# A causal linear-attention layer with a gated feed-forward: the states' matmuls ahead of the norms', and five queues put in another order

## The chip, the cores and the metric

One core of a Trainium2 chip runs the whole program. The metric is the device time of one execution in microseconds (us); of several runs the median is given. Less is better.

## What is computed

```python
x = L0_attn_X                        # 16 batches x 512 rows x 128
xn = layernorm(x)
q, k, v = xn @ Wq.T, xn @ Wk.T, xn @ Wv.T          # 16 heads of 64
q, k = q / max_row(norm(q)), k / max_row(norm(k))  # one maximum for each batch and head
num = cumsum(v) + q @ cumsum(k outer v)            # causal, along the rows
den = arange(1, n + 1) + q . cumsum(k)
s = (num / den) @ Wo.T + bo
g = silu((silu(xn @ Wg.T) * (xn @ Wu.T)) @ Wd.T)   # hidden 384, integer weights / 127
return x + s * g
```

## The kernel before

Everything runs in f16 products of split numbers: a tensor is kept as a rounded part (_hi) and the rest (_lo), and each product is three matmuls (split_product, L582: hi x hi, hi x lo, lo x hi). The rounding is ScalarE's (an ACTIVATE of 128 x 512), the rest is a subtraction on VectorE where the source lies in PSUM, on GpSimd where it lies in SBUF.

The heads go in pairs. The loop runs over 16 batches (b) and in each over eight pairs (t = 0 to 7), u = 8b + t; each engine has its own written-out body for one pair, and semaphores tie the five together. The order within a body is fixed by hand, so an instruction that waits holds up all that stand behind it on its engine. A body works on three pairs at once: it projects and normalises pair n = u + 2, makes the scores of pair u + 1, and attends for pair u. A layer norm for the batch after, the feed-forward, and the output stage of the batch before are spread over the eight bodies: ln_moments and ln_rstd_of at t = 0, ln_apply and rows_lo at 1, sum_xn at 2, turn_mixed at 3, sum_values at 4 and 6, ffn_gate at 1, 3, 5, ffn_up at 2, 4, 6, ffn_down at 7.

TensorE's body (L822): values (v of the next half batch, bank b_s), project_qk(n) (banks b_q and b_k, which want q_lo and k_lo of the pair before), then three matmuls of the feed-forward, at t = 0 three of project_out in their place, at t = 7 the nine of ffn_down; the wait for k_sq and norms(n) (L629: f32 matmuls that sum the squares over the 64 rows of a head, 32 columns of the array each, bank b_n); the wait for o_ready and states(u) (L646: 18 matmuls of k_tok with v, 64 columns of the array each); project_out(u - 3) (bank b_y; not here at t = 0); spread_norms(n) (L641: wants norm_cols, which VectorE makes from the norms); scores(u + 1) (L660); sums_before, attend_before (want state_lo), and attend_own for head 0 and head 1 (L690: each wants its w_lo).

The normalising loop of a pair: norms on TensorE, reduce_norms on VectorE (L1187: a maximum over 256 columns, then norm_cols), spread_norms on TensorE, norms_of_heads on VectorE (L1194: norm_sq, norm_prod), invert_norms on GpSimd (L446: the power -1/2), scale_k on ScalarE (L940: k_hi), split_k on VectorE (L1210: k_lo), and then the next pair's K projection may write b_k.

VectorE's body: normalise(u - 1) (L1178: o), batch work, v_lo, layer-norm work, reduce_norms(n), split_q(n), split_state(u), norms_of_heads(n), make_weights of both heads (L1168: the mask), in the very first pair wo_t and scale_output (five instructions), split_k(n). ScalarE's: v_hi, squares of q and k, q_hi, w_hi of head 1, state_hi, o_hi, batch work, k_hi, w_hi of head 0 for the next pair. GpSimd's: split_weights (w_lo) of head 0, at t = 0 ln_rstd_of and scale_gate (gate_up), split_weights of head 1, invert_norms(n), batch work, outputs_lo (o_lo). SyncE issues the DMA transposes of k (turn_keys), of o (turn_outputs) and of the normalised rows, and the loads and stores.

At the end the last pair's o is turned on TensorE (L912) and not by a DMA, behind project_out(PAIRS - 2), which wants the DMA of o_lo of the pair before; then the last project_out, mix (L1219), turn_mixed, add_residual and one store of 256 KB follow one upon the other.

## Time and profile before

| | us |
|---|---|
| median of 3 runs | 976.52 (973.27 to 977.78) |
| the profiled execution's own time | 975.64 |
| its span, first to last instruction | 973.8 |
| TensorE busy (share of the span) | 931.0 (96%) |
| its weight loads | 590.4 (61%) |
| VectorE busy | 811.2 (83%) |
| ScalarE busy | 726.9 (75%) |
| GpSimd busy | 635.0 (65%) |
| mean granted TensorE clock | 0.989 |

Matmuls are pipelined: a row's duration holds the array's depth too, so two rows that follow one another without a wait start closer together than the duration says. In TensorE's rows I therefore read starts, in the other engines' rows start and duration. The page's waits are an engine's idle time ahead of an instruction and what ended it; in them GpSimd's wait for w_hi (211.8 us in total) and ScalarE's for norm_inv (115.4 us) lead, and idle time of an engine on which nobody waits costs nothing. The chain that ended last is TensorE's for 63% of the span and GpSimd's for 13%.

### The profile page before, as it was taken

Reading aid. Unit: us, or ns where it says so; the run is one execution under the profiler, and the core shown is the slowest. Engines: PE = TensorE matmul, PEld = TensorE weight load, DVE = VectorE, ACT = ScalarE, POOL = GpSimd, SP = SyncE. Lnnn points to the kernel's source line nnn. Section 1 sums busy time; section 2 is a strip of 40 time slices with the busy share of each in tenths; the row PEclk is TensorE's granted clock in tenths of the full one; section 3 lists DMA queues with packets and bytes.
Section 4 is the critical chain, followed back from the end, with each engine's and each line's share of the span. In section 5 each row is a group of like instructions: output and inputs, shape, how many; then the busy total and the mean of one; then the engine's idle time right before and its main releaser. Section 6 shows DMA issues by size and latency. Waiting matters only on the chain.

```text
span 973.8 us, 38487 instructions
## 1 busy us (share of the span) xinstructions
PE 931.0 (96%) x15063; PEld 590.4 (61%) x15063; DVE 811.2 (83%) x1949; ACT 726.9 (75%) x1348; POOL 635.0 (65%) x668
## 2 busy tenths in 40 slices
PE   4799999999999999999999999999999999999996
PEld 1356666666666666566666665666666666656663
DVE  6787988878888888888888898888888888798783
ACT  5487777777777787777877777777777778777772
POOL 6376756757666666766666676675766666676664
PEclk9899999999999999999999999999999999999998
DMA  4035353453535344443554525344343534534443
GB/s 143 18 64 84 62 110 68 86 90 71 103 66 107 67 84 94 65 109 66 86 91 72 106 59 103 74 86 91 71 101 68 111 65 78 97 69 97 68 84 64
DMA packets 288820, 80.20 MB, mean 82 GB/s; under 512 B 262016, under 2 KB 288256, under 8 KB 288640
## 3 DMA queue, kind: packets, MB, share of 16 engines
q1 hardware_dynamic: 288640, 77.73, 41.9%
q8 instruction: 121, 1.98, 0.9%
q14 instruction: 59, 0.48, 0.2%
HBM read 11.08 MB, written 4.19 MB: 16 GB/s over the span
## 4 chain that ended last, share of the span: by engine, by line
PE 63%; POOL 13%; issue 12%; DVE 8%; ACT 3%; DMA 1%; POOLq 0%; DVEq 0%; ACTq 0%
PE b_o L694 7%; PE b_s L668 7%; POOL w_lo L457 7%; PE b_o L653 6%; PE b_n L637 6%; PE b_s L584 4%; PE b_s L586 4%; PE b_s L585 4%; PE b_y L584 3%; PE b_k L584 2%; PE b_o L687 2%; PE b_k L585 2%; PE b_k L586 2%; PE b_y L586 2%; PE b_y L585 2%
## 5 line engine op out<-in xcount | busy, mean ns | idle before, releaser
L457 POOL TENSOR_TENSOR w_lo<-weights,w_hi 128x512 f16<-128x512 f32 x256 | 296.1, 1157 | 217.1 <-ACT w_hi L958 211.8
L1172 DVE SCALAR_TENSOR_TENSOR weights<-b_s,causal 128x512 f32<-128x512 f32 x256 | 164.8, 685 | 38.0 <-PE b_s L668 37.7
L945 ACT ACTIVATE k_hi<-b_k,norm_inv 128x512 f16<-128x512 f32 x127 | 87.4, 688 | 114.0 <-POOL norm_inv L450 114.0
L958 ACT ACTIVATE w_hi<-weights 128x512 f16<-128x512 f32 x256 | 160.8, 629 | 2.6 <-DVE weights L1172 1.6
L463 POOL TENSOR_TENSOR o_lo<-o,o_hi 128x512 f16<-128x512 f32 x127 | 147.3, 1160 | 1.0 <-ACT o_hi L971 1.0
L694 PE MATMUL b_o<-v_hi,w_hi 128*128 128x66 f16 x1024 | 114.7, 194 | 3.6 <-POOL w_lo L457 3.6
L450 POOL TENSOR_TENSOR norm_inv<-norm_prod,minus_half 128x1 f32<-128x1 f32 x128 | 69.2, 541 | 73.7 <-DVE norm_prod L1201 68.6
L694 PE MATMUL b_o<-v_lo,w_hi 128*128 128x66 f16 x1024 | 113.6, 193 | 0.0
L694 PE MATMUL b_o<-v_hi,w_lo 128*128 128x66 f16 x1024 | 113.0, 193 | 0.0
L951 ACT ACTIVATE v_hi<-b_s 128x512 f16<-128x512 f32 x128 | 76.3, 596 | 47.0 <-PE b_s L586 46.9
L1189 DVE TENSOR_REDUCE b_n<-b_n 128x1 f32<-128x256 f32 x128 | 55.3, 432 | 63.7 <-PE b_n L637 62.8
L653 PEld LDWEIGHTS b_o<-v_hi,k_tok 128*64 128x64 f16 x1536 | 72.8, 109 | 54.5 <-issue 53.4
L694 PEld LDWEIGHTS b_o<-v_hi,w_hi 128*128 128x128 f16 x1024 | 92.6, 97 | 15.1 <-issue 4.9
L1212 DVE SCALAR_TENSOR_TENSOR k_lo<-b_k,norm_inv,k_hi 128x512 f16<-128x512 f32 x127 | 94.4, 743 | 3.5 <-ACT k_hi L945 3.3
L694 PEld LDWEIGHTS b_o<-v_lo,w_hi 128*128 128x128 f16 x1024 | 94.2, 97 | 3.7
L668 PE MATMUL b_s<-q_hi,k_hi 64*128 64x128 f16 x1024 | 93.7, 219 | 0.7 <-DVE v_lo L1162 0.7
L694 PEld LDWEIGHTS b_o<-v_hi,w_lo 128*128 128x128 f16 x1024 | 94.3, 97 | 0.0
L1207 DVE SCALAR_TENSOR_TENSOR q_lo<-b_q,head_scale,q_hi 128x512 f16<-128x512 f32 x127 | 94.2, 742 | 0.0
L653 PE MATMUL b_o<-v_hi,k_tok 128*64 128x198 f16 (+2 forms) x1536 | 91.9, 225 | 1.3 <-issue 0.6
L668 PE MATMUL b_s<-q_lo,k_hi 64*128 64x128 f16 x1024 | 92.4, 216 | 0.0
L668 PE MATMUL b_s<-q_hi,k_lo 64*128 64x128 f16 x1024 | 92.4, 216 | 0.0
L1184 DVE TENSOR_TENSOR o<-b_o,rden 128x512 f32<-128x512 f32 x128 | 88.5, 692 | 4.4
(255 smaller groups left out, 2927.9 us busy)
## 6 DMA issues: line engine op xcount, KB each, us to landing
x_in<-X SPq DMA_DIRECT2D x16, 256.0 KB, 3.4
x_res<-X SPq DMA_DIRECT2D x16, 256.0 KB, 3.4
out<-out_sb SPq DMA_DIRECT2D x16, 256.0 KB, 2.6
k_tok<-k_hi SPq DMA_TRANSPOSE x128, 2.4
k_tok<-k_lo SPq DMA_TRANSPOSE x128, 3.0
oT_hi<-o_hi SPq DMA_TRANSPOSE x127, 3.0
oT_lo<-o_lo SPq DMA_TRANSPOSE x127, 2.4
wv<-WvT SPq DMA_DIRECT2D x1, 512.0 KB, 3.9
```

What stands on the lines that cost most here:

```text
L457: pool.tensor_tensor(w_lo[:, h], weights[:, h], w_hi[:, h], ALU.subtract).then_inc(w_lo_ready[h], 1)
L463: pool.tensor_tensor(o_lo[:, u % 2], o[:, u % 2], o_hi[:, u % 2], ALU.subtract)\
L584: pe.matmul(out_ps, s_hi, m_hi, start=start, stop=False, skip_group_check=True)
L653: mm = pe.matmul(st_ps[h * DH:(h + 1) * DH, j:3], k_tok[:, u % 2, k_part, j, h * DH:(h + 1) * DH], moving.to_broadcast([P, 3 - j, VE]), st ...
L668: mm = pe.matmul(b_s_both[:, h, cols], k_part[rows, u % 2, cols], q_part[rows, u % 3, cols], start=(p == 0), stop=(p == 2), skip_group_che ...
L694: mm = pe.matmul(o_bank(h)[:, c], w_part[:, h, c], v_part[:, half, c, 2 * pair + h, :], start=False, stop=(c == C - 1 and p == 2), skip_gr ...
L945: act.activation(k_hi[:, n % 2], k_bank(n), ACT.Copy, scale=norm_inv[:, 0:1]).then_inc(k_hi_ready, 1)
L958: act.activation(w_hi[:, h], weights[:, h], ACT.Copy).then_inc(w_hi_ready[h], 1)
L1172: dve.scalar_tensor_tensor(out=weights[:, h], in0=b_s_both[:, h].rearrange("p (c q) -> p c q", c=C), scalar=W_SCALE, in1=causal_all, op0=A ...
L1184: dve.tensor_tensor(o[:, u % 2].rearrange("p c h e -> p h c e"), o_banks[:, :, :, 0:DH], rden[:, :, :, :].to_broadcast([P, 2, C, DH]), ALU ...
L1207: dve.scalar_tensor_tensor(out=q_lo[:, n % 3], in0=q_bank(n), scalar=head_col[:, n % NP:n % NP + 1], in1=q_hi[:, n % 3], op0=ALU.mult, op1 ...
L1212: dve.scalar_tensor_tensor(out=k_lo[:, n % 2], in0=k_bank(n), scalar=norm_inv[:, 0:1], in1=k_hi[:, n % 2], op0=ALU.mult, op1=ALU.subtract) ...
```

## The change

Five parts. On TensorE states(u), with its wait for o_ready, moves ahead of the wait for k_sq and of norms(n); the other waits and project_out keep their places. On GpSimd the second split_weights and invert_norms move ahead of ln_rstd_of and scale_gate (they differ from before in the bodies of t = 0 alone), and the rounding rest of W_o moves from pair 0 to pair 1 of the first batch, with ScalarE's part of it. In the head, VectorE's and ScalarE's instructions stand in another order, and in pair 0 split_k(2) goes ahead of wo_t and scale_output. In the last pair VectorE makes w_lo of head 1. At the end the turn of the last o goes ahead of project_out(PAIRS - 2), and mix, turn, addition and store of the last batch run in two halves, on the banks b_n and b_k.

```diff
@@ SyncE @@
             batches(body)
-            store(NB - 1)
-            sp.wait_ge(out_stored, 16 * NB)
+            for half in range(2):
+                sp.wait_ge(out_ready, NB + half)
+                sp.dma_start(out_dram[NB - 1][:, 2 * half:2 * half + 2, :], out_sb[:, 2 * half:2 * half + 2, :])\
+                    .then_inc(out_stored, 16)
+            sp.wait_ge(out_stored, 16 * (NB + 1))
@@ GpSimd, body @@
                     split_weights(u, 0)
+                    if u + 1 < PAIRS:
+                        split_weights(u, 1)
+                    if u + 2 < PAIRS:
+                        invert_norms(u + 2)
                     if t == 0 and not last:
                         ln_rstd_of(b + 1)
                     if t == 0 and not first:
                         scale_gate(b - 1)
-                    split_weights(u, 1)
-                    if u + 2 < PAIRS:
-                        invert_norms(u + 2)
...
-                    if first and t == 0:
+                    if first and t == 1:
                         pool.wait_ge(wo_hi_ready, 1)
                         pool.tensor_tensor(wo_p[1][:, :, :], wo_t[:, :, :], wo_p[0][:, :, :],
                                            ALU.subtract).then_inc(wo_lo_ready, 1)
@@ TensorE, body @@
                         project_out(u - 3)
 
+                    if some(u):
+                        pe.wait_ge(o_ready, u)
+                    states(u, half, pair, NP * b + (4 if t < 4 else 8))
                     if more:
                         pe.wait_ge(k_sq_ready, n + 1)
...
                     if more:
                         norms(n)
-                    if some(u):
-                        pe.wait_ge(o_ready, u)
-                    states(u, half, pair, NP * b + (4 if t < 4 else 8))
-
@@ TensorE, end @@
             project_out(PAIRS - 3)
-            project_out(PAIRS - 2)
             pe.wait_ge(o_ready, PAIRS)
             for c in range(C):
                 mm = pe.transpose(b_q[:, c * P:(c + 1) * P], o[:, (PAIRS - 1) % 2, c].rearrange("p h e -> p (h e)"),
                                   ident[:, :])
             mm.then_inc(oT_ps_last, 1)
+            project_out(PAIRS - 2)
             project_out(PAIRS - 1)
-            turn_mixed(NB - 1)
+            for half in range(2):
+                pe.wait_ge(mixed_ready, NB + half)
+                for i in range(2):
+                    c = 2 * half + i
+                    mm = pe.transpose(last_banks[half][:, i * P:(i + 1) * P], mixed[:, c * P:(c + 1) * P], ident[:, :])
+                mm.then_inc(final_ps, 1)
@@ ScalarE, head and body @@
             square_q(1)
+            square_k(1)
             scale_q(0)
-            square_k(1)
...
                     if not (first and t == 0):
                         copy_outputs(u - 1)
+                    if first and t == 1:
+                        act.wait_ge(wo_t_ready, 1)
+                        act.activation(wo_p[0][:, :, :], wo_t[:, :, :], ACT.Copy).then_inc(wo_hi_ready, 1)
                     if t == 1 and not last:
                         copy_rows(b + 1)
                     if t in (2, 4, 6):
                         hidden_hi(b, t // 2 - 1)
-                    if first and t == 0:
-                        act.wait_ge(wo_t_ready, 1)
-                        act.activation(wo_p[0][:, :, :], wo_t[:, :, :], ACT.Copy).then_inc(wo_hi_ready, 1)
@@ VectorE @@
+            def split_last_weights(u):
+                dve.wait_ge(w_hi_ready[1], u + 1)
+                dve.wait_ge(o_ps, 2 * u)
+                dve.tensor_tensor(w_lo[:, 1], weights[:, 1], w_hi[:, 1], ALU.subtract).then_inc(w_lo_ready[1], 1)
...
             dve.wait_ge(head_step, 4)
+            reduce_norms(0)
...
             dve.wait_ge(head_step, 6)
-            ln_statistics(1)
-            reduce_norms(0)
+            norms_of_heads(0)
             split_q(0)
-            norms_of_heads(0)
             reduce_norms(1)
-            split_q(1)
-            norms_of_heads(1)
             split_k(0)
             dve.wait_ge(v_filled, 2)
             split_values(0, 0, 1, first_banks[0])
+            norms_of_heads(1)
+            split_q(1)
             split_xc(0)
             split_values(0, 1, 2, first_banks[1])
             split_k(1)
             split_values(0, 2, 3, first_banks[2])
+            ln_statistics(1)
             split_values(0, 3, 4, first_banks[3])
...
+                    if u == PAIRS - 1:
+                        split_last_weights(u)
                     split_state(u)
...
                         make_weights(u + 1, 1)
+                    if more:
+                        split_k(n)
                     if first and t == 0:
...
                         scale_output()
-                    if more:
-                        split_k(n)
...
-            mix(NB - 1)
-            add_residual(NB - 1)
+            dve.wait_ge(y_part, PAIRS)
+            dve.wait_ge(gate_up_ready, NB)
+            for half in range(2):
+                cols = slice(half * N // 2, (half + 1) * N // 2)
+                dve.scalar_tensor_tensor(out=mixed[:, cols], in0=b_y[:, cols], scalar=bo_t[:, :], in1=gate_up[:, cols],
+                                         op0=ALU.add, op1=ALU.mult).then_inc(mixed_ready, 1)
...
+            for half in range(2):
+                dve.wait_ge(final_ps, NB + half)
+                dve.tensor_tensor(out_sb[:, 2 * half:2 * half + 2, :].rearrange("p c d -> p (c d)"),
+                                  last_banks[half][:, 0:N // 2],
+                                  x_res[:, 2 * half:2 * half + 2, :].rearrange("p c d -> p (c d)"), ALU.add)\
+                    .then_inc(out_ready, 1)
```

## Rows read from the trace of the kernel before

Columns: start us, duration us, engine, line, operation, out<-in by the program's names, shapes, count; in brackets the idle time of the engine ahead of it and what ended it. PE is TensorE, DVE VectorE, ACT ScalarE, POOL GpSimd.

**Rows 1.** TensorE's instructions in order of time, pair 2 of the eighth batch
```profile
463.30 0.38 PE L586 MATMUL b_s<-x_hi,wu_lo 128*128 128x512 f16 x1
463.72 0.41 PE L637 MATMUL b_n<-q_sq,head_sum 128*32 128x256 f32 x2
...
463.97 0.39 PE L637 MATMUL b_n<-k_sq,head_sum 128*32 128x256 f32 x2
464.29 0.28 PE L653 MATMUL b_o<-v_hi,k_tok 128*64 128x198 f16 x2
...
464.80 0.20 PE L653 MATMUL b_o<-v_hi,k_tok 128*64 128x66 f16 x2
464.94 0.39 PE L584 MATMUL b_y<-oT_hi,wo_hi 128*128 128x512 f16 x1
...
465.81 0.23 PE L668 MATMUL b_s<-q_hi,k_hi 64*128 64x128 f16 x2
```

**Rows 2.** ScalarE in order of time, the same pair
```profile
463.07 0.60 ACT L932 ACTIVATE k_sq<-b_k 128x512 f32<-128x512 f32 x1
```

**Rows 3.** TensorE in order of time, pair 0 of that batch
```profile
449.34 0.38 PE L586 MATMUL b_y<-oT_hi,wo_lo 128*128 128x512 f16 x1
...
450.02 0.39 PE L637 MATMUL b_n<-k_sq,head_sum 128*32 128x256 f32 x2
...
451.15 0.39 PE L643 MATMUL b_n<-norm_cols,head_rows 128*128 128x4 f32 x2
451.47 0.23 PE L668 MATMUL b_s<-q_hi,k_hi 64*128 64x128 f16 x2
```

**Rows 4.** VectorE in order of time, the same pair
```profile
450.47 0.43 DVE L1189 TENSOR_REDUCE b_n<-b_n 128x1 f32<-128x256 f32 x1 [0.41 <-PE b_n L637]
...
452.13 1.15 DVE L1201 SCALAR_TENSOR_TENSOR norm_prod<-norm_sq,head_scale_sq 128x1 f32<-128x1 f32 x1
```

**Rows 5.** GpSimd in order of time, the same pair
```profile
450.13 1.01 POOL L444 TENSOR_TENSOR ln_rstd<-ln_var,minus_half 128x4 f32<-128x4 f32 x1 [1.40 <-DVE ln_var L1134]
...
452.11 1.16 POOL L457 TENSOR_TENSOR w_lo<-weights,w_hi 128x512 f16<-128x512 f32 x1
453.36 0.54 POOL L450 TENSOR_TENSOR norm_inv<-norm_prod,minus_half 128x1 f32<-128x1 f32 x1
```

**Rows 6.** TensorE in order of time, the second head's product of that pair
```profile
453.41 0.19 PE L694 MATMUL b_o<-v_hi,w_hi 128*128 128x66 f16 x1 [0.26 <-POOL w_lo L457]
```

**Rows 7.** TensorE in order of time, pair 1, the first scores matmul
```profile
459.05 0.23 PE L668 MATMUL b_s<-q_hi,k_hi 64*128 64x128 f16 x2
```

**Rows 8.** TensorE in order of time, pair 7 of the batch before
```profile
442.69 0.39 PE L586 MATMUL b_s<-hid_hi,wd_lo 128*128 128x512 f32 x1
443.01 0.41 PE L637 MATMUL b_n<-q_sq,head_sum 128*32 128x256 f32 x2
```

**Rows 9.** VectorE in order of time, end of pair 2
```profile
467.89 0.74 DVE L1212 SCALAR_TENSOR_TENSOR k_lo<-b_k,norm_inv,k_hi 128x512 f16<-128x512 f32 x1
```

**Rows 10.** VectorE in order of time, pair 1, the layer norm's last step
```profile
456.76 1.11 DVE L1144 TENSOR_SCALAR xn<-x_in,ln_mean,ln_rstd 128x128 f32<-128x128 f32 x4
```

**Rows 11.** ScalarE in order of time, the head
```profile
25.80 0.69 ACT L945 ACTIVATE k_hi<-b_k,norm_inv 128x512 f16<-128x512 f32 x1 [1.26 <-POOL norm_inv L450]
```

**Rows 12.** VectorE in order of time, the head
```profile
29.48 0.22 DVE L1201 SCALAR_TENSOR_TENSOR norm_prod<-norm_sq,head_scale_sq 128x1 f32<-128x1 f32 x1
...
30.28 0.68 DVE L1162 SCALAR_TENSOR_TENSOR v_lo<-b_s,v_hi 128x512 f16<-128x512 f32 x1
```

**Rows 13.** VectorE in order of time, pair 0 of the first batch
```profile
46.10 1.22 DVE L1436 TENSOR_TENSOR wo_t<-wo_s,col_down 128x1024 f32<-128x1024 f32 x1
```

**Rows 14.** TensorE in order of time, pair 1 of the first batch
```profile
49.82 0.39 PE L584 MATMUL b_k<-x_hi,wk_hi 128*128 128x512 f16 x1 [2.35 <-DVE k_lo L1212]
```

**Rows 15.** TensorE in order of time, the end
```profile
964.67 0.38 PE L586 MATMUL b_y<-oT_hi,wo_lo 128*128 128x512 f16 x1
```

**Rows 16.** VectorE in order of time, the end
```profile
968.47 0.75 DVE L1225 SCALAR_TENSOR_TENSOR mixed<-b_y,bo_t,gate_up 128x512 f32<-128x512 f32 x1 [1.62 <-PE b_y L586]
```

More of the change, by code:

```diff
@@ L203, in build @@
         first_banks = (b_s_both[:, 0], b_s_both[:, 1], b_s_both[:, 0], b_s_both[:, 1])
+        last_banks = (b_n, b_k)
         def sums_bank(b):
@@ L1447, in _ @@
                               oT_hi[:, (PAIRS - 1) % 3], ALU.subtract).then_inc(oT_lo_last, 1)
-            mix(NB - 1)
-            add_residual(NB - 1)
+            dve.wait_ge(y_part, PAIRS)
[4 more added lines that the diff above has]
+                                         op0=ALU.add, op1=ALU.mult).then_inc(mixed_ready, 1)
+            dve.wait_ge(res_loaded, 16 * NB)
+            dve.wait_ge(out_stored, 16 * (NB - 1))
+            for half in range(2):
[4 more added lines that the diff above has]
+                    .then_inc(out_ready, 1)
 def kernel(L0_attn_X, L0_attn_Wq, L0_attn_Wk, L0_attn_Wv, L0_attn_Wo, L0_attn_bo,
```

## Prediction, made before the changed kernel was timed

> **What bounds the kernel now.** I read the page first (TensorE is the busiest engine by far), then the chain of work that ended last: through pairs 2 to 6 of a batch it hardly leaves TensorE, and round pair 0 it runs through GpSimd. So the time is TensorE's own program plus the places where it waits, and I went through TensorE's instructions in order of time. A pair here is one step of the inner loop, t = 0 to 7, and L is the start of the last projection matmul ahead of the norms.
>
> In pair 2 of the eighth batch the last projection starts at 463.30. The norms start .42 later, their last matmul at +.67, the state products run from +.99 to +1.50, b_y follows at +1.64 and the scores at +2.51 [rows 1]. Two 512-column matmuls start .22 apart, so .20 of the .42 is not streaming. The Square of k ends at 463.67 and the norms start .05 behind it [rows 2]: the wait for k_sq is real, and small, because the three feed-forward matmuls lie ahead of it. Where k_sq is long there (pair 7, behind the nine down-projection matmuls), the norms still start .32 after the last matmul [rows 8]. So entering another tile shape costs some .10, and k_sq itself only .10 a pair.
>
> The other wait of TensorE is round pair 0. From scores to scores, pair 0 to pair 1 takes 459.05 - 451.47 = 7.58 [rows 3, 7], pair 1 to pair 2, with the same matmuls, 465.81 - 459.05 = 6.76 [rows 1, 7]. The .82 between them is GpSimd: ln_rstd at 450.13 and gate_up behind it push w_lo of head 1 to 452.11 and norm_inv to 453.36 [rows 5], so the second attention product starts at 453.41 on a wait for w_lo [rows 6], and the K projection of pair 1 comes late too.
>
> **The change part by part.**
>
> Norms behind the states. Of a plain pair the order becomes: projection, states, norms, b_y, spread, scores. States start at L+.32 (the .32 of rows 8, as k_sq is no longer ahead) and last .51, to +.83. From states to norms I take the .14 that lies between states and b_y [rows 1]; bounds .03 (66 columns streamed and no cost of entry) and .32 (what norms to states takes). Norms start at +.97, the last at +1.22. That hides the k_sq wait, worth .10. But it shortens what stands between the norms and the spread matmul, which needs VectorE's answer. Before, states and b_y covered that answer. What the answer takes is seen in pair 0, where only the states are between: the last norms matmul starts at 450.02, the reduction, with VectorE idle, at 450.47 [rows 3, 4], the spread at 451.15, so 1.13 after, and the scores .32 behind it [rows 3]. Now b_y alone is between: .32 to get into it and .87 from b_y to the scores [rows 1] would put the scores at +2.41, but the answer puts the spread at 1.22+1.13 = +2.35 and the scores at +2.67. Before: +2.51. **Each plain pair gets .16 longer, not shorter.**
>
> Pair 7 has no k_sq wait to hide: its scores stood .10 earlier, at +2.41 (.32 for .42), and now at +2.67: +.26. Pair 0 has its b_y ahead of the norms, so nothing at all is left between norms and spread: before, 451.47 - 449.34 = +2.13 [rows 3], now +2.67: +.54.
>
> A second path could be longer still: norms, norm_prod, GpSimd's power, k_hi, k_lo, next K projection. k_lo starts 467.89 - 463.97 = 3.92 after the norms [rows 1, 9]; with its .74 and .06 the K projection could start 4.72 after them. By the spread path it starts at 1.13+.32 (scores), 1.87 (scores to the next pair's values, that is 6.76 less 2.51 and the 2.38 from the first values matmul to L, eleven times .216), 1.30 (six matmuls): 4.62. So at most .10 more; part of the 3.92 is VectorE's wait for later scores, and I take 0.
>
> GpSimd's order. Both split_weights and the power come first; ln_rstd (1.01) and gate_up behind it follow. The .82 of pair 0 to 1 goes. Queued behind them now are o_lo and the next w_lo, each 1.16 like the w_lo of rows 5: counted from the power at 2.95 after the norms, ln_rstd, gate_up, o_lo and w_lo end at some 7.2, the attention of pair 1 wants w_lo at 9.2, and ln_apply wants rstd at 5.8. SyncE's turn of o_lo and the keys behind it get 1.1 later in that pair; they aren't used for two pairs. Price 0 of these. One price I do set: VectorE's norm_prod at 452.13 took 1.15, to the very end of the w_lo that GpSimd had started at 452.11 [rows 4, 5], where another, with GpSimd idle, took .22 [rows 12]. Now ln_apply (1.11 for four instructions, [rows 10]) falls on that o_lo and w_lo. If VectorE gets in first, w_lo of pair 1 is put off by a microsecond and the next norm_prod with it: I take .10 a batch, bounds 0 and .7.
>
> A whole batch: 5 x .16 (pairs 2 to 6) + .26 + .54 + (.16 - .82) (pair 1) + .10 = +1.04; times the 14 batches between first and last: **+14.6**.
>
> Head. First power and first k_hi hang on GpSimd's wd_lo, which the new orders of VectorE and ScalarE don't bring forward, so k_hi(0) stays at 25.80 or .3 later [rows 11]. But VectorE no longer goes through the second norm_prod, behind the second spread, ahead of k_lo(0), which ran before v_lo(1) at 30.28 [rows 12]: k_lo(0) goes right behind k_hi(0) and v_lo(1) at some 27.5, and the two waits for v_lo that order TensorE's next values go with it. Against 2.8 stand the .3 and a part of the bn_stats now placed last: -2.2. In the first pairs wo_t (1.22, 46.10 [rows 13], with scale_output 2.05) moves behind k_lo(2), and the 2.35 of TensorE's wait at 49.82 [rows 14] goes; the same 2.05 now stand ahead of normalise(0), on which the next states wait, so I keep .8 of it. The W_o rounding in pair 1 delays GpSimd by 2 us with .3 left visible, and pairs 0 to 7 of this batch pay .54 + 6 x .16 + .26 = 1.8 less .1. Head and first batch: -2.2 - .8 - .1 + 1.7 = **-1.4** (-4 to 0).
>
> Last batch: no layer norm, hence no stall to win: .54 + 3 x .16, and pairs 4 to 6, without value projections, between .16 and .54 each, .3 taken: **+1.9**.
>
> End. The transposes of the last pair now go ahead of b_y of pair 126, whose DMA they waited behind. That b_y's last matmul stays at 964.67 [rows 15], and the last b_y follows at once: .22 + .43 + .38 + .05 later the product is done, at 965.75, for 968.47 [rows 16]: -2.7. Mix, transposes, addition and store in two halves overlap half of each .7 us stage: -.7 (0 to -1.2). w_lo of head 1 on VectorE in the last pair has over 2 us until it is wanted: 0. Together **-3.4**.
>
> Sum: -1.4 + 14.6 + 1.9 - 3.4 = +11.7. The profiled execution took 975.64, .9 under the median of the runs: 987.3 in its terms, **988.2** for the median.
>
> **Rivals.**
> Cheap handovers (faster). All .16s hang on where the last norms matmul stands. If states started at L+.25 and norms .03 behind them, it would be at +1.04, not +1.22: a plain pair -.02, pair 7 +.08, pair 0 +.36. A batch: -.10 + .08 + .36 - .84 + .10 = -.40, times 14 is -5.6; first batch -2.6, last +.5, end -3.4: -11.1, hence 965.4. It decides from .10 a pair (11.7 over some 122 pairs). Against it: each change of shape in rows 1 and 8 shows .09 to .11 beyond streaming. The Trainium skill, TensorEngine Tiling (Array Packing), Key Properties, says that changing the tiling mode drains TensorE; three changes a pair before and after, so by it this rival fails, and rows 1 and 8 agree. Chance .14.
> VectorE and GpSimd in each other's way (slower). If GpSimd's w_lo gets in between the four ln_apply instructions, these end 1.16 later, the reduction of pair 1 some .7 late, and w_lo of head 1 may get in as well: +.6 to +1.1 a batch, +8 to +15: 996 to 1003. For it: the 1.15 of norm_prod, and that both queues are full there. Against it: VectorE is asked first. The Trainium skill, SBUF — State Buffer, Who interferes with whom, has an exclusive lock on a shared port pair for VectorE in a two-port mode or with two SBUF inputs, held for the instruction by whoever comes first; rows 4 and 5 agree for norm_prod, and by it ln_apply would be caught as well. Chance .10.
> The GpSimd part doesn't do what it says: another late operand (k_hi, a key turn: the states ask for it .67 earlier) keeps the .82 in place: +11.5, 999.7. Chance .04.
> About no change: the .16 is in part hidden, say by a faster answer, or the first batch gains all 4: 972 to 981. Chance .12. The forecast itself, 982 to 995: .60.
>
> **Numbers.** A measurement here can tell about 0.5% from no change (971.6 to 981.4). Faster .14, same .12, slower .74. The range leaves out the far part of both ends: 969 to 1000.
>
> **What would show it.** In the profile after, spread matmuls on a wait for norm_cols in nearly all pairs (before, where b_y is between, none); scores to scores 6.92 for pairs 1, 2 and 6; 6.9 for pair 0; k_hi waiting as long as before. norm_prod in pair 0 back to .22. ln_apply over 1.3 would show the port. The prediction falls if the states start much under .3 after the last projection, or if the reduction starts sooner than .45 after the last norms matmul.

## The result, and the profile after

The changed kernel takes **1006.54 us** (median of 4 runs, 1005.5 to 1007.94) beside 974.89 us for the kernel before on the same chip: ratio **1.0322** (95% interval 1.0302 to 1.0342), slower by 31.6 us. The forecast was 988.2, with a range of 969 to 1000. The sign is right, the size is off by 18 us, and the time lies outside the range.

I cut the profiled execution (1005.5 us, its span 1003.8) at the first scores matmul of each pair and set it beside the same cuts of the kernel before.

| stretch, us | before | after | change | forecast |
|---|---|---|---|---|
| start to first scores, and first batch | 97.76 | 95.33 | -2.4 | -1.4 |
| batches 2 to 15 | 810.80 | 844.95 | **+34.2** | +14.6 |
| last batch, to its last scores | 44.80 | 46.56 | +1.8 | +1.9 |
| end | 20.48 | 16.94 | -3.5 | -3.4 |

Only the middle is far off. There, in an undisturbed batch, from the scores of the pair before to the scores in pair t:

| pair t | 0 | 1 | 2 | 3 | 4 | 5 | 6 | 7 | batch |
|---|---|---|---|---|---|---|---|---|---|
| before | 6.38 | 7.58 | 6.75 | 7.09 | 7.22 | 7.40 | 6.75 | 8.71 | 57.88 |
| after | 6.91 | **8.20** | 6.91 | 7.25 | 7.38 | 7.56 | 6.91 | 8.99 | 60.10 |

Everything but t = 1 is the forecast to .02 us. At t = 1 it said 6.92, and .10 for the layer norm; the measured pair is 1.28 over the 6.92.

From the page of the kernel after, the busy time of each engine and the shares of the chain that ended last:

```profile
PE 941.5 (94%) x15063; PEld 578.4 (58%) x15063; DVE 833.5 (83%) x1952; ACT 719.7 (72%) x1348; POOL 634.3 (63%) x667
...
POOL 47%; issue 45%; DVE 3%; PE 2%; DMA 1%; ACT 1%; POOLq 1%; SPq 0%; DVEq 0%
```

VectorE is busy for 22 us more than before with three instructions more in 1952: something makes its instructions longer. The layer norm's last step alone (64 instructions) takes 43.1 us for 18.1. The chain names GpSimd for 47% of the span, where TensorE had 63%. I don't read that as GpSimd being the bound: it is busy for 634.3 us as before (635.0), and the run held, below, makes it wait and is faster. TensorE now waits for an answer in every pair, so the chain leaves TensorE there; why it goes on through GpSimd and not VectorE was not followed up.

The longest waits of the same kernel (engine and line of what waits, what it waited for: total us, how often, longest):

```profile
ACT k_hi L955 <- POOL norm_inv L455: 215.5, 128, 2.5
POOL w_lo L462 <- ACT w_hi L968: 188.2, 161, 4.6
POOL norm_inv L455 <- DVE norm_prod L1216: 161.9, 126, 3.2
DVE b_n L1204 <- PE b_n L643: 114.5, 111, 2.9
PEld b_n L649 <- DVE norm_cols L1206: 94.9, 128, 1.8
```

The last line is the new one: the spread waits for norm_cols in each of the 128 pairs (18 times before). The first has grown too, from 115.4 us. And GpSimd waits for w_hi 161 times only, of 255 instructions: for the others w_hi was there already, and the w_lo went at once.

TensorE in pair 2 of the eighth batch, in order of time, the counterpart of [rows 1]:

```profile
477.81 0.38 PE L592 MATMUL b_s<-x_hi,wu_lo 128*128 128x512 f16 x1
478.12 0.28 PE L659 MATMUL b_o<-v_hi,k_tok 128*64 128x198 f16 x2
...
478.63 0.20 PE L659 MATMUL b_o<-v_hi,k_tok 128*64 128x66 f16 x2
478.76 0.41 PE L643 MATMUL b_n<-q_sq,head_sum 128*32 128x256 f32 x2
...
479.02 0.39 PE L643 MATMUL b_n<-k_sq,head_sum 128*32 128x256 f32 x2
...
479.34 0.39 PE L590 MATMUL b_y<-oT_hi,wo_hi 128*128 128x512 f16 x1
...
480.16 0.38 PE L649 MATMUL b_n<-norm_cols,head_rows 128*128 128x4 f32 x2
480.47 0.23 PE L674 MATMUL b_s<-q_hi,k_hi 64*128 64x128 f16 x2
```

With L = 477.81 the states start at +.31 (forecast .32), the norms at +.95 (.97), the last norms at +1.21 (1.22), the spread at +2.35 (2.35), the scores at +2.66 (2.67). The handovers between shapes cost what rows 1 and 8 said.

Now pair 1, where the forecast fails. TensorE:

```profile
470.82 0.39 PE L643 MATMUL b_n<-k_sq,head_sum 128*32 128x256 f32 x2
...
473.25 0.39 PE L649 MATMUL b_n<-norm_cols,head_rows 128*128 128x4 f32 x2 [1.29 <-DVE norm_cols L1206]
473.56 0.23 PE L674 MATMUL b_s<-q_hi,k_hi 64*128 64x128 f16 x2
```

From the last norms matmul to the spread it is 2.43, not 1.13. VectorE in the same stretch (the counterpart of [rows 10]; the two lines behind the dots are the second and third of the four layer-norm instructions alone):

```profile
469.73 2.92 DVE L1154 TENSOR_SCALAR xn<-x_in,ln_mean,ln_rstd 128x128 f32<-128x128 f32 x4
472.57 0.42 DVE L1204 TENSOR_REDUCE b_n<-b_n 128x1 f32<-128x256 f32 x1
...
469.98 1.20 DVE L1154 TENSOR_SCALAR xn<-x_in,ln_mean,ln_rstd 128x128 f32<-128x128 f32 x1
...
471.10 1.29 DVE L1154 TENSOR_SCALAR xn<-x_in,ln_mean,ln_rstd 128x128 f32<-128x128 f32 x1
```

and GpSimd (the counterpart of [rows 5], from the power of pair 0 on):

```profile
466.32 0.55 POOL L455 TENSOR_TENSOR norm_inv<-norm_prod,minus_half 128x1 f32<-128x1 f32 x1 [0.92 <-DVE norm_prod L1216]
466.83 1.02 POOL L449 TENSOR_TENSOR ln_rstd<-ln_var,minus_half 128x4 f32<-128x4 f32 x1
467.82 1.04 POOL L488 TENSOR_TENSOR gate_up<-gate,out_up 128x512 f32<-128x512 f32 x1
468.82 1.16 POOL L468 TENSOR_TENSOR o_lo<-o,o_hi 128x512 f16<-128x512 f32 x1
469.94 2.38 POOL L462 TENSOR_TENSOR w_lo<-weights,w_hi 128x512 f16<-128x512 f32 x2
```

The four layer-norm instructions took 1.11 before and take 2.92 now. The second one ends .08 after the first w_lo, the third .08 after the second w_lo. ln_rstd and gate_up, 2.03 us of work now behind the power, leave GpSimd so far behind that o_lo and both w_lo run all but without a gap from 468.82 to 472.32, across the layer norm's 469.73; the reduction on which the spread waits starts at 472.57. In the kernel before no GpSimd instruction ran beside the layer norm's 456.76 to 457.87 [rows 10]:

```profile
455.21 1.16 POOL L457 TENSOR_TENSOR w_lo<-weights,w_hi 128x512 f16<-128x512 f32 x1 [0.20 <-ACT w_hi L958]
458.09 1.16 POOL L457 TENSOR_TENSOR w_lo<-weights,w_hi 128x512 f16<-128x512 f32 x1 [1.72 <-ACT w_hi L958]
```

The changed kernel holds the same comparison in itself. In its first batch there is no gate_up to make yet, GpSimd is idle at the layer norm, and VectorE's row is the old one:

```profile
48.80 1.11 DVE L1154 TENSOR_SCALAR xn<-x_in,ln_mean,ln_rstd 128x128 f32<-128x128 f32 x4
```

In each of the 14 batches after it the four take 2.92. Which engine comes first at a seam between two of them doesn't show in the starts. The first w_lo starts at 469.94, .04 ahead of VectorE's second instruction; the second w_lo alone starts .06 behind VectorE's third (471.10), and the VectorE instruction is the long one both times:

```profile
471.16 1.16 POOL L462 TENSOR_TENSOR w_lo<-weights,w_hi 128x512 f16<-128x512 f32 x1
```

### The profile page after: what moved, and what is told of

Its sections match the earlier page's. It is cut to its first block, busy times and chain, and to the rows that moved or that the text cites. A ratio compares the mean times of both kernels' runs of the same rounds, so it can differ in the third digit from the quotient of the medians.

```text
span 1003.8 us, 38489 instructions
## 1 busy us (share of the span) xinstructions
PE 941.5 (94%) x15063; PEld 578.4 (58%) x15063; DVE 833.5 (83%) x1952; ACT 719.7 (72%) x1348; POOL 634.3 (63%) x667
## 4 chain that ended last, share of the span: by engine, by line
POOL 47%; issue 45%; DVE 3%; PE 2%; DMA 1%; ACT 1%; POOLq 1%; SPq 0%; DVEq 0%
POOL w_lo L462 28%; POOL o_lo L468 6%; POOL norm_inv L455 6%; POOL hid_lo L473 5%; POOL ln_rstd L449 1%; POOL xs_lo L481 1%; DMA wk<-WkT 1%; POOL gate_up L488 1%; DMA oT_lo<-o_lo 0%; DVE v_lo L1172 0%; PE b_o L659 0%; PE b_s L674 0%; PE b_s L590 0%; ACT k_hi L955 0%; POOLq L454 0%
## 5 line engine op out<-in xcount | busy, mean ns | idle before, releaser
L649 PEld LDWEIGHTS b_n<-norm_cols,head_rows 128*128 128x128 f32 x256 | 38.1, 188 | 94.9 <-DVE norm_cols L1206 94.9
```

## The experiments

Two theories stood for the missing 18 us. **Port**: the layer norm's instructions at t = 1 lose to GpSimd's w_lo because gate_up lies ahead of them; 1.3 us in each of 14 batches. **Answer**: the shorter cover between norms and spread costs more than the .16, .26 and .54 a pair, and the long layer norm is only beside it. A third question was whether the parts at the head and at the end bring what I gave them. Each run's ratio is to the kernel before on the same chip, which took 974.6 to 974.7 us.

### gate_later: scale_gate to t = 1

```diff
                     if t == 0 and not last:
                         ln_rstd_of(b + 1)
-                    if t == 0 and not first:
-                        scale_gate(b - 1)
...
                         outputs_lo(u - 1)
+                    if t == 1 and not first:
+                        scale_gate(b - 1)
```

> The changed kernel with gate_up made by GpSimd at t = 1 behind o_lo, instead of at t = 0 behind the power. Theory (the extra of pair 1 is two w_lo of GpSimd slipping in between the four ln_apply instructions): w_lo of pair 1 is then done a microsecond sooner, ln_apply waits for at most its tail, takes 1.1 to 1.5 us instead of 2.9, and pair 0 to pair 1 takes 6.9 to 7.0 us between scores instead of 8.20; 15 x 1.28 = 19 us come off 1006.5: some 988. Rival (pair 1 waits for the later order of GpSimd as such, its power or w_lo, not for the lock): it stays near 8.2 and the time near 1006.

Measured: 988.22 us (987.01 to 988.46), ratio 1.0140 (1.0123 to 1.0156). That is 18.3 less than the changed kernel; 14 x 1.29 is 18.1. Scores to scores at t = 1 is 465.16 - 458.25 = 6.91. GpSimd, then VectorE, round the layer norm of this kernel, in order of time:

```profile
460.70 1.16 POOL L468 TENSOR_TENSOR o_lo<-o,o_hi 128x512 f16<-128x512 f32 x1
461.81 1.16 POOL L462 TENSOR_TENSOR w_lo<-weights,w_hi 128x512 f16<-128x512 f32 x1
464.04 1.15 POOL L462 TENSOR_TENSOR w_lo<-weights,w_hi 128x512 f16<-128x512 f32 x1 [1.06 <-ACT w_hi L968]
...
462.61 1.22 DVE L1154 TENSOR_SCALAR xn<-x_in,ln_mean,ln_rstd 128x128 f32<-128x128 f32 x4
464.16 0.43 DVE L1204 TENSOR_REDUCE b_n<-b_n 128x1 f32<-128x256 f32 x1 [0.33 <-PE b_n L643]
```

With GpSimd 1.04 us less behind, its second w_lo isn't ready when the layer norm runs: it waits for w_hi until 464.04. The layer norm still overlaps the last .36 of the first w_lo and takes 1.22 for 1.11, and VectorE is free .33 before the norms come, so the answer takes its usual time. That the median is the forecast's 988.2 to the digit is in part luck: by the same cuts as above, its head with the first batch came to -.4 and its end to -2.4 where the forecast had -1.4 and -3.4, and this forecast had no late key turns in it (below).

### held: the same work and order, GpSimd made to wait

This tries the order of the two engines with all work left where it is. One wait puts GpSimd's first w_lo at t = 1 behind the last layer-norm instruction.

```diff
                     u = b * NP + t
+                    if t == 1 and not last:
+                        pool.wait_ge(xn_ready, b + 2)
                     split_weights(u, 0)
```

> The changed kernel, with GpSimd's first w_lo of pair 1 made to wait until ln_apply is done; order and work of every engine stay as they are. Theory (the 1.28 of pair 1 is whole w_lo instructions that get in between two ln_apply instructions, as measured in gate_later by their absence): ln_apply takes 1.1 us, w_lo of pair 1 ends a microsecond later than without the wait and meets norm_prod, .0 to .2: pair 1 takes 6.9 to 7.1 for 8.20, the time 988 to 991. Rival (GpSimd has too much ahead of pair 1's attention, whoever goes first): pair 1 stays over 7.7, 999 or more.

Measured: 987.02 us (985.09 to 989.28), ratio 1.0124 (1.0093 to 1.0155); t = 1 is 464.62 - 457.71 = 6.91. VectorE, then GpSimd:

```profile
462.08 1.11 DVE L1156 TENSOR_SCALAR xn<-x_in,ln_mean,ln_rstd 128x128 f32<-128x128 f32 x4
...
461.17 1.16 POOL L468 TENSOR_TENSOR o_lo<-o,o_hi 128x512 f16<-128x512 f32 x1
463.27 2.28 POOL L462 TENSOR_TENSOR w_lo<-weights,w_hi 128x512 f16<-128x512 f32 x2 [0.94 <-DVE xn L1156]
```

GpSimd idles .94 ahead of its two w_lo, and the kernel is 19.5 us **faster** than the changed one for it (I had expected 988 to 991). Nothing was taken off either engine. So the 18 us come from w_lo running beside the layer norm, and not from the amount of work.

### norms_first: the states back behind the norms, the rest of the change kept

```diff
-                    if some(u):
-                        pe.wait_ge(o_ready, u)
-                    states(u, half, pair, NP * b + (4 if t < 4 else 8))
                     if more:
                         pe.wait_ge(k_sq_ready, n + 1)
...
                         norms(n)
+                    if some(u):
+                        pe.wait_ge(o_ready, u)
+                    states(u, half, pair, NP * b + (4 if t < 4 else 8))
```

> The changed kernel with the states back behind the norms; all else stays changed. Theory (what VectorE's answer costs is covered again by states and b_y): plain pairs back to 6.75, pair 7 to 8.71, pair 0 to 6.38. Pair 1 keeps the collision of ln_apply with w_lo, of which .5 more is covered: ln_apply ends 8.65 after the norms of pair 0, the spread follows .68 behind, so pair 1 takes some 8.2 (before: 7.58). A batch 58.5 for 57.88 before; with head and last batch's end won (6 us), the whole some 976 to 979: no change against before. Rival (GpSimd's order is a gain by itself, .82 a batch): 957 to 961.

Measured: 979.22 us (978.56 to 980.56), ratio 1.0052 (1.0031 to 1.0072). From scores to scores, t = 1 is 8.20 here too, in TensorE's rows and then VectorE's:

```profile
454.45 0.23 PE L674 MATMUL b_s<-q_hi,k_hi 64*128 64x128 f16 x2
...
462.65 0.23 PE L674 MATMUL b_s<-q_hi,k_hi 64*128 64x128 f16 x2
```

```profile
458.82 2.92 DVE L1154 TENSOR_SCALAR xn<-x_in,ln_mean,ln_rstd 128x128 f32<-128x128 f32 x4
```

The layer norm takes 2.92 again, with TensorE in its old order. Answer is out as the cause of the 18 us: pair 1 is 8.20 whether the states stand ahead or behind. The time is what was expected (976 to 979) or just over it, and the GpSimd part of the change turns out a loss by itself in the middle batches: a batch is 58.49 us against 57.88 before, although the .82 of pair 0 is gone.

### both: norms first and scale_gate at t = 1

The edits of gate_later and of norms_first together.

```diff
-                    if t == 0 and not first:
-                        scale_gate(b - 1)
...
                         outputs_lo(u - 1)
+                    if t == 1 and not first:
+                        scale_gate(b - 1)
...
                         norms(n)
+                    if some(u):
+                        pe.wait_ge(o_ready, u)
+                    states(u, half, pair, NP * b + (4 if t < 4 else 8))
```

> Norms first and gate_up at t = 1, the rest as changed. Theory: no exposed answer and no collision, every pair at TensorE's own length (6.75 plain, 6.38 pair 0, 6.75 pair 1): 57.05 a batch for 57.88, times 15 is -12.5, with -6 of head and end: some 957. Rival: a stall of another operand stays in pair 1: 965 or more.

Measured: **959.77 us** (958.94 to 960.48), ratio 0.9850 (0.9834 to 0.9866): the fastest form, 15 us under the kernel before. I had expected 957; the batch came as expected, the 6 us for head and end came only in part. Scores to scores at t = 1 is 452.54 - 445.78 = 6.76, a batch 57.06. GpSimd:

```profile
449.35 1.17 POOL L462 TENSOR_TENSOR w_lo<-weights,w_hi 128x512 f16<-128x512 f32 x1
451.57 1.15 POOL L462 TENSOR_TENSOR w_lo<-weights,w_hi 128x512 f16<-128x512 f32 x1 [1.06 <-ACT w_hi L968]
```

The four kernels make a square:

| median, us | gate at t = 0 | gate at t = 1 |
|---|---|---|
| states ahead of the norms | 1006.54 | 988.22 |
| norms ahead of the states | 979.22 | 959.77 |

Down a column, the states' place is worth 27.3 and 28.5 us; along a row, the gate's is worth 18.3 and 19.5. The two add up to within 1.2 us.

### states_only: of the change only the states' place

The kernel before with this edit:

```diff
+                    if some(u):
+                        pe.wait_ge(o_ready, u)
+                    states(u, half, pair, NP * b + (4 if t < 4 else 8))
                     if more:
                         pe.wait_ge(k_sq_ready, n + 1)
...
                         norms(n)
-                    if some(u):
-                        pe.wait_ge(o_ready, u)
-                    states(u, half, pair, NP * b + (4 if t < 4 else 8))
```

> The kernel before with the states alone put ahead of k_sq and norms. Theory: plain pairs +.16, pair 7 +.26, pair 0 +.54. GpSimd's old order makes no wait for w_lo any more, as the attention comes later, but its norm_prod and power stay late: pair 1 some 7.2 for 7.58; no collision with ln_apply. A batch +1.2, times 15 is +18, key turns +2: 993 to 996. Rival (the reorder hides the wait for k_sq, .10 a pair, and is a gain by itself): 960 to 970.

Measured: 997.99 us (996.23 to 998.58), ratio 1.0240 (1.0221 to 1.0258), some 2 us over what I expected. t = 0 is 6.91, as expected; t = 1 is 468.81 - 461.42 = 7.39 where I had 7.2, which over 14 batches is 2.7 us, the excess and a little more. In its pair 0 VectorE's norm_prod takes .81 beside a w_lo (GpSimd's row, below it), where the changed kernel has .22:

```profile
462.08 0.81 DVE L1201 SCALAR_TENSOR_TENSOR norm_prod<-norm_sq,head_scale_sq 128x1 f32<-128x1 f32 x1
...
461.71 1.16 POOL L457 TENSOR_TENSOR w_lo<-weights,w_hi 128x512 f16<-128x512 f32 x1
```

### y_ahead: the cover gone altogether

If the answer of 1.13 us is what the spread waits for, taking b_y from between as well must make every plain pair as much longer as b_y had hidden. On top of gate_later, project_out moves ahead of the states in all pairs.

```diff
-                    if t == 0 and not first:
+                    if first and t == 3:
+                        pe.wait_ge(wo_hi_ready, 1)
+                        pe.wait_ge(wo_lo_ready, 1)
+                    if not first or t >= 3:
                         project_out(u - 3)
...
-                    if t and not (first and t < 3):
-                        project_out(u - 3)
```

> gate_later with project_out ahead of the states in every pair, so that nothing stands between the norms and the spread. Theory (the spread comes 1.13 us after the last norms matmul whatever stands between, so each thing moved away from there is paid in full): plain pairs 6.91 + .65 = 7.56, pair 0 as it was, 6.91; 7 x 15 x .65 = 68 us more, 1056. Rival (the longer pair is due to the order of the tile shapes, not to VectorE's answer): plain pairs stay at 6.9 to 7.0, time near 990.

Measured: 1057.18 us, one run. A plain pair takes 503.84 - 496.29 = 7.55. TensorE in one:

```profile
494.84 0.39 PE L643 MATMUL b_n<-k_sq,head_sum 128*32 128x256 f32 x2
495.97 0.39 PE L649 MATMUL b_n<-norm_cols,head_rows 128*128 128x4 f32 x2 [0.75 <-DVE norm_cols L1204]
496.29 0.23 PE L674 MATMUL b_s<-q_hi,k_hi 64*128 64x128 f16 x2
```

From the last norms matmul to the spread it is 1.13 once more. The answer was the same in every order tried here, and TensorE's order only decided how much work lay over it: with b_y gone from there, a plain pair is 7.55 - 6.91 = .64 longer, all of b_y's three matmuls.

### tail_only: the new end in the kernel before

Of the change only the parts for TensorE's end, the halves of mix, addition and store; w_lo of the last pair stays on GpSimd.

```diff
-            project_out(PAIRS - 2)
             pe.wait_ge(o_ready, PAIRS)
...
             mm.then_inc(oT_ps_last, 1)
+            project_out(PAIRS - 2)
             project_out(PAIRS - 1)
-            turn_mixed(NB - 1)
+            for half in range(2):
+                pe.wait_ge(mixed_ready, NB + half)
...
```

> The kernel before with the new end of the last batch alone. Theory: -3.4 (2.7 from the last transposes ahead of b_y of pair 126, .7 from the halves), 971.2. Rival (two stores in place of one give it back): 973 to 975.

Measured: 971.43 us (970.13 to 972.87), ratio 0.9964 (0.9951 to 0.9978), -3.3 us between the medians, expected -3.4. In the changed kernel VectorE's end reads, in order of time (the counterpart of [rows 16]):

```profile
996.60 0.69 DVE L1463 TENSOR_TENSOR oT_lo<-b_q,oT_hi 128x512 f16<-128x512 f32 x1 [1.38 <-ACT oT_hi L1118]
...
999.45 0.88 DVE L1469 SCALAR_TENSOR_TENSOR mixed<-b_y,bo_t,gate_up 128x256 f32<-128x256 f32 x2 [2.16 <-PE b_y L592]
...
1000.90 0.41 DVE L1475 TENSOR_TENSOR out_sb<-b_k,x_res 128x256 f32<-128x256 f32 x1
```

### head_only: the new head in the kernel before

VectorE's and ScalarE's order in the head, split_k(2) ahead of wo_t, W_o's rounding in pair 1. Of ScalarE's and VectorE's part:

```diff
             square_q(1)
+            square_k(1)
             scale_q(0)
-            square_k(1)
...
+                    if first and t == 1:
+                        act.wait_ge(wo_t_ready, 1)
...
-            ln_statistics(1)
-            reduce_norms(0)
+            norms_of_heads(0)
             split_q(0)
...
+                    if more:
+                        split_k(n)
                     if first and t == 0:
```

> The kernel before with the head's new order on VectorE and ScalarE and the scaling of W_o behind split_k(2). Theory: the first scores 2 to 3 us sooner; of the stall at the K projection of pair 1 only part comes off, as normalise(0) waits behind wo_t: -2 to -3 in all, 972. Rival (the head's gain is eaten by the first pairs): 974 to 976.

Measured: 974.38 us (971.98 to 975.5), ratio 0.9992 (0.9981 to 1.0003): no gain, where I expected 2 to 3 us. The first scores do come sooner, at 32.32 for 35.17. But pairs 0 and 2 of the first batch then take 10.00 and 7.86 for 8.27 and 6.39, and the granted clock is lower there. The table of windows, 30 to 40 us, of the kernel before, this one and the changed kernel (window and its length, busy us of TensorE, its weight loads, VectorE, ScalarE and GpSimd with instruction counts, granted clock, two DMA columns):

```profile
30.00:40.00 10.00, 7.04 (x50) 3.06 (x50) 7.61 (x13) 5.42 (x9) 3.57 (x3) 0.81 0.15 31
```

```profile
30.00:40.00 10.00, 8.65 (x50) 3.71 (x47) 6.97 (x17) 4.46 (x7) 1.57 (x2) 0.57 0.11 21
```

```profile
30.00:40.00 10.00, 7.25 (x76) 3.36 (x74) 8.34 (x27) 5.68 (x10) 1.63 (x2) 0.95 0.10 21
```

.57 is the mean of a stretch spent mostly at the lower of TensorE's two levels, 1.2 GHz; the changed kernel's profiled execution had .95 with the same head and kept 2.4 us of it. But 2.85 us at the first scores is the most that the traces show. The old head's first scores stand at 35.17, 33.37, 33.95 and 33.95 in four kernels (the one before, tail_only, states_only, old_head), the new head's at 32.13 to 32.48 in eight. So the new head is there .9 to 3.0 us sooner, and how much of that is left behind it goes with the clock; no run held the clock fixed.

### wo_later: wo_t and W_o's rounding a pair later still

On top of both, wo_t and scale_output at t = 1 (VectorE) and the rounding at t = 2 (ScalarE and GpSimd).

```diff
-                    if first and t == 0:
+                    if first and t == 1:
...
-                    if first and t == 1:
+                    if first and t == 2:
```

> Norms first and gate_up at t = 1 (959.8), with wo_t and scale_output in pair 1 and the rounding of W_o in pair 2. Theory: normalise(0) no longer waits behind 2 us of VectorE; -1.5 against that kernel, 958. Rival: the 2 us only move to pair 1, whose k_lo is already made, and pair 2's GpSimd is late: 960 or more.

Measured: 960.24 us (959.89 to 960.74), ratio 0.9850 (0.9831 to 0.9869); both had 0.9850. The 1.5 us that I expected aren't there.

### old_head: both, with the head of the kernel before

The kernel before with GpSimd's new order, scale_gate at t = 1 and the new end. GpSimd's part:

```diff
                     split_weights(u, 0)
-                    if t == 0 and not last:
-                        ln_rstd_of(b + 1)
-                    if t == 0 and not first:
-                        scale_gate(b - 1)
                     split_weights(u, 1)
...
+                    if t == 0 and not last:
+                        ln_rstd_of(b + 1)
...
                         outputs_lo(u - 1)
+                    if t == 1 and not first:
+                        scale_gate(b - 1)
```

> The kernel before with the new order of GpSimd, gate_up at t = 1 and the new end, but the old head and the old first pairs. Theory (head_only showed no gain by itself): the head's order is worth nothing here either, 974.7 - 12.5 - 3.4 = 958.8, as 'both' within its interval. Rival (the head's gain of 2.4 seen in the changed kernel's profile is real): 962.

Measured: 960.23 us (957.87 to 960.58), ratio 0.9845 (0.9822 to 0.9868), the same as both. The head's new order is worth nothing that these runs can tell.

## Why the prediction was wrong

**The step that failed** is the price of VectorE's layer norm beside GpSimd: "I take .10 a batch, bounds 0 and .7". It measured 1.28, 1.18 a batch over the price, which is 16.5 us of the 18.3 in 14 batches. The other 3.1 of the middle are late key turns, priced at 0 (below), and the head and first batch came out 1.0 better than the forecast. By parts of a batch: for the states' place the forecast had 5 x .16 + .26 + .54 + .16 = 1.76, and gate_later less both is 58.81 - 57.06 = 1.75. For GpSimd's order it had -.82 + .10 = -.72, and norms_first less the kernel before is 58.49 - 57.88 = +.61. The parts taken one by one miss by 1.33 a batch and the changed kernel by 1.18, because its pair 1 is 8.20 in either order of TensorE, so the .16 for that pair isn't paid on top.

The reasoning had the pieces. It counted what is queued behind the power (7.2 us), saw that ln_apply falls on o_lo and w_lo, and had in norm_prod's 1.15 an instruction stretched to the end of a w_lo [rows 4, 5]. Then it said "VectorE is asked first" and put the loss at most at .7, less than one w_lo. In the trace the four instructions aren't one unit. VectorE does start first (469.73, w_lo at 469.94), and its first instruction is not lengthened; but the two behind it stand beside a w_lo each and take .86 and .95 more, 1.81 together. VectorE's slack ahead of the reduction, of over .4 (in held the layer norm ends at 463.19 and the reduction starts at 463.62), takes a part of that, and 1.28 is left. The rival with this mechanism named even the second w_lo; it had chance .10 and a price of .6 to 1.1, so even its end, 1003, fell short. The right question was not who is asked first but whether GpSimd has an instruction ready to start while the four run: gate_up makes that so, and gate_later and held undo it in two ways.

The Trainium skill, SBUF — State Buffer, Who interferes with whom, says that a VectorE instruction in a 2-port mode, which tensor_scalar can enter, and a GpSimd one share a port pair: whoever issues first has it for the whole instruction and the other is blocked. The trace agrees in that the instructions of 1.20 and 1.29 end with a w_lo each, and held, where GpSimd comes later, has 1.11 for all four. It doesn't show at the layer norm that the order of issue decides, as the second w_lo starts .06 behind the VectorE instruction that it lengthens. In the last pair of the changed kernel it fits: there VectorE's own w_lo starts first (989.80, .79 long) and GpSimd's, at 990.00, takes 1.61 for 1.16. I had cited that rule and said that by it ln_apply would be caught as well, and still gave the row of one small instruction as the measure of what it would cost. That the lock, and not some other cause that goes with two engines at once, stretches them was not isolated; gate_later and held show only that the overlap with w_lo does.

**Steps that held.** The .16 a plain pair, .26 for pair 7 and .54 for pair 0 (6.91, 8.99, 6.91 measured; 6.91, 8.97, 6.92 by the forecast), and with them the answer of 1.13 and the handovers. norm_prod in pair 0 is back to .22 (at 466.03). w_lo of pair 0's second head no longer holds TensorE: both has 6.76 at t = 1. Spread matmuls wait for norm_cols in all pairs. The last batch (+1.8 for +1.9) and the end (-3.5 for -3.4) came as priced. The cheap-handover rival is out: the states start at +.31.

**Steps that missed by little.** The head: -2.2 was there at the first scores of the profiled execution (2.8) and isn't kept, as head_only and old_head show; I had reckoned the head's gain at a constant clock. The .8 for wo_t moved isn't to be seen either, and the sum there (-2.2 - .8 - .1 + 1.7) holds a -.1 without a source and leaves out the .3 that the text had set for the W_o rounding. Of the signs named, one failed: k_hi was to wait as long as before, and ScalarE's wait for norm_inv rose from 115.4 to 215.5 us. It goes with the states' place (209.3 in states_only, 104.2 in both), and no pair got longer by it: all but t = 1 came as forecast.

**The second step that failed** is the price 0 for the key turns. The middle batches have 34.2 - 14 x 2.22 = 3.1 us more than undisturbed ones. These lie in twelve pairs, mostly t = 4 and 6, of up to 7.74 for 7.38 and 7.67 for 6.91. In each of the twelve the first states matmul starts .09 behind the landing of the turn of k_lo, which took up to 4.7 us from issue to landing, where the median is 2.4; the states now ask for it .67 earlier. In the worst, pair 6 of the eleventh batch, the turn issued at 683.84 lands 4.4 later, and the states start 1.07 behind the last projection and not .31. SyncE's issue, then TensorE's last projection and first states matmul:

```profile
683.84 1.25 SPq L365 DMA_TRANSPOSE k_tok<-k_lo  x1
...
687.22 0.38 PE L592 MATMUL b_s<-x_hi,wu_lo 128*128 128x512 f16 x1
688.29 0.28 PE L659 MATMUL b_o<-v_hi,k_tok 128*64 128x198 f16 x2 [0.70 <-issue]
```

I had given that operand a part in a rival of chance .04. No run was made for it, but the traces of the others go with it: the middle batches are 1.4 to 3.7 us over undisturbed ones in the four kernels whose states follow the projection at once, and 0 to .7 in those where the norms or b_y stand between. Why single turns land late is open.

## What to carry to other kernels

Before you move work from between a request and its answer, time the answer alone (here 1.13 us, in the one pair where nothing hides it) and count what is left over it; the price of a pair with nothing else in its way then followed to .02 us. Where VectorE runs a burst of short instructions on the critical path beside GpSimd, each of them can be lengthened by most of a long GpSimd instruction, as two of the four were here, so look at how full GpSimd's queue is when the burst begins; a microsecond of uncritical work taken out ahead of that, or a wait that holds the other engine back, was worth 18 to 19 us here. And run the parts of a change apart: this one's good parts (power first, new end), with the states left in place and the gate put later, are 14.5 us faster than before (old_head), and 46 us faster than all of it together.

## What the runs showed of the hardware that I had not expected

- Four VectorE instructions of some .28 us each took 2.92 us with two GpSimd subtractions of 1.16 beside them, and 1.11 when GpSimd waited for them. The GpSimd rows beside them were not lengthened. In the last pair, where VectorE made one w_lo and GpSimd the other from .20 later on, it was GpSimd's that took 1.61.
- Holding an engine back made the kernel faster (held, 987.02 for 1006.54).
- The granted clock from 30 to 40 us was .81, .57 and .95 in three profiled executions. First scores 2.85 us sooner in the profiled execution came out as nothing in the median of head_only.
